# Turning the softmax tiles of a two-layer kernel on TensorE, with the query tiles in reverse order

### What is the reference?

```python
# x: (16, 2048, 1024) float32
def block0(x):                       # linear attention
    q, k, v = phi(q), phi(k), v      # of x @ w_qkv.T, phi = elu + 1, 16 heads of 64
    S += k[:, None] * v[None, :];  z += k          # token by token
    out = (S applied to q) / max(z . q, 1e-6)
    return out @ w_out.T
def block1(x):                       # softmax attention and feed-forward over 512 chosen tokens
    _, idx = jax.lax.top_k(x @ w_router, 512)
    h = rmsnorm(x_sel, g1);  q, k, v = h @ W_qkv.T
    att = softmax(where(causal, q k / sqrt(64), -inf));  o = att v
    x_attn = o @ W_out.T
    h2 = rmsnorm(x_sel + x_attn, g2)
    x_ff = silu(h2 @ W1.T) * (h2 @ W2.T) @ W3.T    # DFF = 2730
    return x.at[idx].set(x_sel + x_attn + x_ff)
x = x + layernorm(block0(layernorm(x)))
x = x + layernorm(block1(layernorm(x)))
```

### Which lines change?

All 64 units become `"p"` groups on TensorE, with their copy on VectorE; the DMA turns and their semaphores go. `unit(u)` gives the query tiles from 3 down to 0, and `row_of` maps the order of work to the rows of the selected tokens. The 16 key and query groups of the second batch are spread over 26 steps instead of 20, and its value groups over 8 steps instead of 4; the first weighted sums of the batch wait for the first half of the values only. At the start, the mask of the first tile goes ahead of the ninth tile's statistics, the sixth tile's statistics go behind the first block's phi, and tiles 4 to 8 of x are loaded behind other weights. Lines where `row_of` only replaces an index are left out.

```diff
--- before.py
+++ after.py
@@ -47,13 +47,12 @@
 W2_AT = (17, 20, 23, 26, 30, 33, 36, 39, 41, 45, 47)
 SEL_QK = [("qk", 9, 8 * half + pair) for pair in range(8) for half in range(2)]
-PE_TURNS = range(8)
 SEL_V = [("v", t, hf) for t in range(32, 36) for hf in range(2)]
 
 
 def step_groups(u):
 
-    r = [("p", u - 2)] if u - 2 in PE_TURNS else []
+    r = [("p", u - 2)] if u >= 2 else []
     r += [("o", 0, qt) for qt in range(4) if OP0[qt] - 1 == u]
     r += [("o", 1, qt) for qt in range(2) if OP1[qt] - 1 == u]
@@ -62,9 +61,11 @@
     if 7 <= u < 11:
         r += [("t", 29 + u, 0), ("t", 29 + u, 1)]
-    r += [SEL_QK[i] for i in range(16) if 11 + i * 20 // 16 == u]
+    r += [SEL_QK[i] for i in range(16) if 11 + i * 26 // 16 == u]
     if 32 <= u < 36:
-        r += [("v", 4 + u, 0), ("v", 4 + u, 1)]
+        r += [("v", 4 + u, 0)]
+    if 36 <= u < 40:
+        r += [("v", u, 1)]
     r += [("u", 0, c) for c in range(17) if 44 + c * 20 // 17 == u]
     for qt in range(4):
@@ -76,7 +77,8 @@
 
 def tail_groups():
-    r = [("op", 1, 2, 0), ("op", 1, 2, 1), ("o", 1, 3), ("u", 0, 17), ("op", 1, 3, 0),
+    r = [("p", 62), ("p", 63)]
+    r += [("op", 1, 2, 0), ("op", 1, 2, 1), ("o", 1, 3), ("u", 0, 17), ("op", 1, 3, 0),
          ("op", 1, 3, 1), ("u", 0, 18), ("u", 0, 19), ("h", 1, 2), ("u", 0, 20),
          ("u", 0, 21), ("h", 1, 3)]
@@ -126,13 +128,13 @@
 
 
-def dma_turns(u):
-
-    return sum(1 for w in range(u % LAG, u + 1, LAG) if w not in PE_TURNS)
-
-
 def unit(u):
-    return u // 32, (u % 32) // 8, u % 8
+    return u // 32, 3 - (u % 32) // 8, u % 8
+
+
+def row_of(b, i):
+
+    return 4 * b + 3 - i
 
 
...
@@ -402,11 +403,11 @@
         def sync_program(e):
             def load_x(m):
-                if 4 <= m < 7:
-                    e.wait_ge(s_wqk[3 * m - 4], 16)
-                elif 7 <= m < 9:
+                if 4 <= m < 6:
+                    e.wait_ge(s_wqk[4 * m - 6], 16)
+                elif 6 <= m < 8:
                     e.wait_ge(s_wv[0], 16)
-                elif 9 <= m < 11:
+                elif 8 <= m < 11:
                     e.wait_ge(s_wv[1], 16)
                 if 8 <= m < 11:
@@ -469,22 +470,10 @@
                     store_row(n - 2)
 
-            def turn_p(u):
-                b, qt, pair = unit(u)
-                e.wait_ge(s_exp, u + 1)
-                e.wait_ge(s_pv, u - LAG + 1)
-                e.dma_start_transpose(
-                    pt[b][u % LAG].ap(0, (128, 2 * (qt + 1)), (1, 128)),
-                    pb[b][u % LAG].c(0, 256 * (qt + 1))).then_inc(s_pT[u % LAG], 16)
-
-            for u in range(NU):
-                if u < 2:
-                    store_row(30 + u)
-                if u not in PE_TURNS:
-                    turn_p(u)
-                if u == 2:
-                    e.wait_ge(s_sc, 32)
-                    e.dma_start(out=g2bc.c(0, 1024), in_=g2_in[:, :]).then_inc(s_fc, 16)
+            for m in range(30, 32):
+                store_row(m)
+            e.wait_ge(s_sc, 32)
+            e.dma_start(out=g2bc.c(0, 1024), in_=g2_in[:, :]).then_inc(s_fc, 16)
             for i in range(3):
                 e.wait_ge(s_ost[i], 16 * (11 if i < 2 else 10))
...
@@ -972,21 +962,24 @@
             for i, key in enumerate(START_QK):
                 phi(key)
-                if i in (11, 14):
-                    x_stats(4 + (i - 11) // 3)
-                if i in (12, 15):
-                    x_shift(4 + (i - 12) // 3)
+                if i == 11:
+                    x_stats(4)
+                if i == 12:
+                    x_shift(4)
+            x_stats(5)
+            x_shift(5)
             keep_turned(4)
             for m in range(6, 8):
                 x_stats(m)
                 x_shift(m)
                 keep_turned(m - 1)
             keep_turned(7)
-            x_stats(8)
             e.wait_ge(s_tri, 16)
             for n in range(NT):
                 groups = [k_ for k_ in period_groups(n) if k_ in PHI]
                 mask_A(n, 0)
+                if n == 0:
+                    x_stats(8)
                 if 25 <= n < 29:
                     keep_selected(n + 7)
...
@@ -1151,7 +1145,7 @@
                 if u >= 2:
                     row_max(u)
-                if u - 2 in PE_TURNS:
+                if u >= 2:
                     keep_turned_p(u - 2)
                 if 4 <= u < 8:
@@ -1171,6 +1165,8 @@
                     if key[0] == "u":
                         keep_up(key)
+            keep_turned_p(62)
+            keep_turned_p(63)
             weigh(22)
             weigh(23)
...
@@ -1423,10 +1419,8 @@
                 if u < LAG:
                     e.wait_ge(s_x1, 32)
-                elif u - LAG in PE_TURNS:
+                else:
                     e.wait_ge(s_g, GI[("p", u - LAG)] + 1)
-                else:
-                    e.wait_ge(s_pT[u % LAG], 16 * dma_turns(u - LAG))
                 k = (u % 4) * 2
                 for i in range(2):
...
@@ -1506,7 +1501,7 @@
                 if key[0] == "op" and key[3] == 1:
                     rms(1, key[2])
-                if key[0] != "op":
+                if key[0] not in ("op", "p"):
                     evict(key)
             def own_row(k):
@@ -1837,13 +1832,12 @@
                 k = 3 * (u // 8) + pair // 3
                 dst, a = sum_bank[k % 2], (pair % 3) * 130
-                if u in PE_TURNS:
-                    wait_evicted(e, ("p", u))
-                else:
-                    e.wait_ge(s_pT[u % LAG], 16 * dma_turns(u))
+                wait_evicted(e, ("p", u))
                 if u % 32 == 0:
+                    wait_evicted(e, ("v", 35 + 4 * b, 0))
+                    e.wait_ge(s_vones, b + 1)
+                if u % 32 == 4:
                     wait_evicted(e, ("v", 35 + 4 * b, 1))
-                    e.wait_ge(s_vones, b + 1)
                 if k == 0:
                     e.wait_ge(s_Sbd, 30)
@@ -1893,8 +1887,10 @@
                     weighted(u - LAG)
             for u in range(NU - LAG, NU):
+                if u < NU - 2:
+                    group(("p", u + 2))
                 weighted(u)
-            for key in tail_groups():
+            for key in tail_groups()[2:]:
                 group(key)
             e.wait_ge(s_w3, 16 * 7)
```

More of the change, by code:

```diff
@@ L353, in build_program @@
             sem("s_fden"), sem("s_fon"))
-        s_pT = [sem(f"s_pT{i}") for i in range(LAG)]
         s_lg, s_rs, s_bs, s_y = sem("s_lg"), sem("s_rs"), sem("s_bs"), sem("s_y")
@@ L646, in gpsimd_program, with gather_y @@
             e.memset(v1.ap(64, (65, 64), (1, 1)), 1.0).then_inc(s_vones, 1)
-            def gather_y(k):
-                e.wait_ge(s_pv, Y_AT[k])
+            def gather_y(i):
+                k = row_of(i // 4, i % 4)
+                e.wait_ge(s_pv, Y_AT[i])
                 gather(r1, k, k, s_yr[k])
@@ L1099, in add_attn @@
                     e.wait_ge(s_g, GI[key] + 1)
-                    a = k * 1024 + hf * 512
+                    a = row_of(b, qt) * 1024 + hf * 512
                     e.tensor_tensor(r1.c(a, 512), r1.c(a, 512),
@@ L1115, in make_h2 @@
                     e.wait_ge(s_fc, 16)
-                e.scalar_tensor_tensor(h2[k % 2].c(0, 1024), r1.c(k * 1024, 1024), fr.c(0, 1),
+                e.scalar_tensor_tensor(h2[k % 2].c(0, 1024),
+                                       r1.c(row_of(b, qt) * 1024, 1024), fr.c(0, 1),
                                        g2bc.c(0, 1024), ALU.mult, ALU.mult
@@ L1305, in evict @@
                         e.wait_ge(s_g, GI[("v", 35 + 4 * b, 1)] + 1)
-                    e.copy(xlnT.ap(b * 4096 + qt * 128, (512, 8), (1, 128)),
+                    e.copy(xlnT.ap((row_of(b, qt) % 4) * 128 + b * 4096, (512, 8), (1, 128)),
                            src.bitcast(BF16)[:, 0:1024].rearrange(
@@ L1443, in sel_roots, with y_row @@
                              ).then_inc(s_rs, 1)
-            def y_row(k):
-                b = k // 4
+            def y_row(i):
+                b, k = i // 4, row_of(i // 4, i % 4)
                 e.wait_ge(s_bs, b + 1)
@@ L1458, in rms @@
                     e.wait_ge(s_g, GI[("h", (k - 2) // 4, (k - 2) % 4)] + 1)
-                flg.up(e.activation(h2[k % 2].c(0, 1024), r1.c(k * 1024, 1024), ACT.Square,
+                flg.up(e.activation(h2[k % 2].c(0, 1024),
+                                    r1.c(row_of(b, qt) * 1024, 1024), ACT.Square,
                                     accum_out=ss.c(0, 1)))
```

### What does the profiler show before the change?

One profiled execution on the slowest core, in us unless ns is written; L12 is line 12 of the kernel. 1 busy time (PEld: TensorE's weight loads), 2 busy tenths in 40 slices (PEclk: granted clock), 3 DMA queues, 4 the chain that ended last, 5 costly groups with the idle time before them and its releaser, 6 DMA issues.

```text
span 1089.6 us, 22506 instructions; the slowest of 8 cores (1076.7 to 1089.6 us)
## 1 busy us (share of the span) xinstructions
PE 981.0 (90%) x6772; PEld 485.3 (45%) x6772; DVE 685.0 (63%) x1530; ACT 572.1 (53%) x1198; POOL 252.4 (23%) x599
## 2 busy tenths in 40 slices
PE   4989999999999999999989876889498799999994
PEld 2444545555455544554444433444244344444441
DVE  3447888888888998887877667353366310442443
ACT  3656767666676666756454335575445243332331
POOL 3000423324233232333344240000010030140101
PEclk9989999999999999999999986999698899999997
DMA  8996545455454554434759326597776279561111
GB/s 163 196 206 151 138 120 127 126 120 144 108 128 126 119 127 106 108 98 117 142 112 166 87 87 122 110 111 134 108 120 107 39 115 168 84 147 55 48 50 58
DMA packets 133333, 127.89 MB, mean 117 GB/s; under 512 B 103862, under 2 KB 104502, under 8 KB 132576
## 3 DMA queue, kind: packets, MB, share of 16 engines
q1 hardware_dynamic: 114384, 75.88, 30.4%
q0 software_dynamic: 18256, 50.33, 24.9%
q10 hardware_dynamic: 576, 0.24, 0.2%
HBM read 114.37 MB, written 20.97 MB: 124 GB/s over the span
## 4 chain that ended last, share of the span: by engine, by line
PE 71%; DVE 8%; DMA 8%; issue 6%; ACT 4%; POOL 2%; DVEq 0%; POOLq 0%; ACTq 0%; SPq 0%
PE pj L1564 18%; PE pj L1630 14%; PE pj L1572 10%; PE pOO L1660 9%; PE pj L1614 3%; DMA arena<-av 3%; PE pj L1908 3%; DMA arena<-arena 3%; PE pXY L1647 2%; PE pOO L1908 2%; PE pXY L1908 2%; PE pOO L1719 1%; DMA arena<-out,arena 1%; DVE arena L779 1%; PE pOO L1686 1%
## 5 line engine op out<-in xcount | busy, mean ns | idle before, releaser
L1564 PE MATMUL pj<-arena 128*128 128x512 bf16 x1280 | 301.1, 385 | 9.5 <-ACT arena L1299 5.0
L1564 PEld LDWEIGHTS pj<-arena 128*128 128x128 bf16 x1280 | 121.0, 99 | 149.3 <-issue 18.8
L1630 PE MATMUL pj<-arena 128*128 128x512 bf16 (+1 forms) x704 | 160.1, 386 | 5.4 <-DVE arena L1108 2.1
L1572 PE MATMUL pj<-arena 128*128 128x512 bf16 x640 | 150.2, 380 | 1.1 <-DMA arena<-av 1.0
L1660 PE MATMUL pOO<-arena 128*128 128x512 bf16 x512 | 123.0, 384 | 2.9 <-ACT arena L1341 2.9
L1630 PEld LDWEIGHTS pj<-arena 128*128 128x128 bf16 (+1 forms) x704 | 68.4, 99 | 88.2 <-issue 12.9
L779 DVE TENSOR_TENSOR arena<-pXY,arena 128x512 bf16<-128x512 f32 x128 | 82.1, 683 | 40.3 <-PE pXY L1647 39.6
L768 DVE SCALAR_TENSOR_TENSOR arena<-arena 128x512 bf16<-128x512 f32 x128 | 85.3, 684 | 21.8 <-ACT arena L1270 21.8
L1572 PEld LDWEIGHTS pj<-arena 128*128 128x128 bf16 x640 | 60.7, 98 | 67.5 <-issue 2.0
L1188 DVE TENSOR_TENSOR arena<-arena 128x512 bf16<-128x512 f32 (+1 forms) x44 | 30.4, 694 | 90.8 <-ACT arena L1318 90.8
L1269 ACT ACTIVATE arena<-pj 128x512 f32<-128x512 f32 x128 | 76.0, 594 | 20.3 <-PE pj L1564 19.6
(11 more groups left out here) (204 smaller groups left out, 1559.8 us busy)
## 6 DMA issues: line engine op xcount, KB each, us to landing
arena<-x_in SPq DMA_DIRECT2D x64, 512.0 KB, 4.6
out<-arena SPq DMA_DIRECT2D x32, 512.0 KB, 3.1
arena<-w POOLq DMA_DIRECT2D x23, 256.0 KB, 5.2
arena<-w POOLq DMA_DIRECT2D x10, 512.0 KB, 7.0
arena<-w POOLq DMA_DIRECT2D x5, 1024.0 KB, 22.8
arena<-aqk POOLq DMA_DIRECT2D x16, 256.0 KB, 12.8
arena<-fqk POOLq DMA_DIRECT2D x16, 256.0 KB, 7.2
arena<-av POOLq DMA_DIRECT2D x2, 1024.0 KB, 35.7
```

What stands on the lines that cost most here:

```text
L1564: r = e.matmul(dst[:, 0:512], wa.c(key[2] * 1024 + k * 128, 128), xlnT.c(base + k * 512, 512), start=(k == 0), stop=(k == 7))
L1572: r = e.matmul(dst[:, 0:512], xlnT.c(base + k * 512 + (key[1] % 4) * 128, 128), wa.c(16384 + key[2] * 4096 + k * 512, 512), start=(k == 0) ...
L1630: r = e.matmul(dst[0:m, 0:512], src.c(a + k * m, m), xlnT.c(b * 4096 + k * 512, 512), start=(k == 0), stop=(k == 7))
```

### What were the times without the change?

| what | value |
| --- | --- |
| time, median of 3 runs | 1097.76 us (1091.82 to 1102.67) |
| the profiled execution's own time | 1091.16 us |
| its span, slowest core | 1089.6 us |
| spans of the 8 cores | 1076.7 to 1089.6 us |
| TensorE matmul busy | 981.0 us, 90% |
| VectorE busy | 685.0 us, 63% |
| ScalarE busy | 572.1 us, 53% |
| GpSimd busy | 252.4 us, 23% |
| mean granted TensorE clock of the slowest core | 0.960 |
| DMA moved | 127.89 MB in 133333 packets, 103862 of them under 512 B |

### What did the forecast say?

TensorE was taken to bound the softmax stage, loosely. Transposes 25.5, less DMA stalls 13.9, clock 12, filled idle time 10 and start 2, gave about -12 us: 1085 us, range 1069 to 1104.

### Faster or slower?

The kernel now needs 0.85% more time.

The kernel became slower: 1103.78 us median against 1094.39 us, 23 runs each, ratio 1.0085 with a 95% interval of 1.0061 to 1.0109. Runs in which one die fell to a far lower clock (up to 1248 us), and the few others over 1.5% above the fastest run of their kernel, are left out of the ratios.

What follows compares the result with a forecast made beforehand.

Steps and rivals of the forecast that it cites:

- VectorE's idle half holds the copies: Softmax stage: 56 more VectorE copies, at most 43 us, fit in its idle half (busy 111.8 of 220 us).
- The term of 10 us for filled idle time: Softmax stage: of 33 us other TensorE idle time, transposes on awaited exponentials and shorter batch-end units fill 10 us.
- The price of the transposes: Softmax stage: 304 added 128x128 transposes on TensorE at 84 ns each cost about 25.5 us.
- The clock did recover: Softmax stage: steadier work holds TensorE's clock, mean 0.86, giving back 12 us, half of 24 us.
- The DMA stalls: Softmax stage: TensorE's stalls on DMA transposes, 9.4 and 4.5 us, are removed, 13.9 us.
- The start: Kernel start: of TensorE's 3.4 us wait for the first masked scores, about 2 us come back.
- The strongest way to the other side: Softmax stage: clock stays near 0.86, idle unfilled; 30 us transposes against 16 us removed waits, about 1111 us; slower by over 1%: 0.16.

### Why was the prediction wrong?

Forecast were about 12 us less, 1085 us in a range of 1069 to 1104, with even chances for faster by over 1%; measured is +0.85% (0.61 to 1.09%), some 9 us more. The median of 1103.8 us lies just inside the edge of the range; the direction was wrong. Below, the stage is the softmax stage from the first row maximum to the last softmax output, and lengths and waits are means over the eight cores where no core is named.

**The main cause of the slowdown is the copy out of PSUM that each turn on TensorE brings with it.** In the kernel after, the stage is 13.7 us longer than before (232.8 against 219.1 us). TensorE waited 16.1 us in it for these copies, against 1.3 us before. With all transposes kept, but VectorE's copy replaced by an instruction of the same length that reads SBUF, so that the next group no longer waited for the PSUM bank, the stage was 7.0 us shorter (225.8 us) and the time came level with before (ratio 1.0002, 0.9965 to 1.0039). With that instruction cut to 2 columns as well, another 3.8 us came off. So 10.8 of the 13.7 us hang on the copy, 7.0 of them on the held bank. The order in which the two were taken away is part of that split.

The time rose by 9 us and not by 13.7 us, as it is that of the slowest core. Before, the cores with the longest DMA waits had the longest stages (212.4 to 224.7 us), and these lost least: on core 1, the slowest, the stage went from 223.9 to 233.2 us.

**The step that failed: VectorE's idle half holds the copies.** The prediction weighed 56 more copies against VectorE's busy share of the stage (111.8 of 220 us) and then gave them no price at all. Their busy time was indeed no trouble by that measure: all 64 came to 30.8 us, under the 43 us allowed for the 56 new ones, and VectorE's busy share of the stage of core 1 rose only from 52 to 60%. But a copy has a place in VectorE's program, behind the row maxima (up to 1.23 us) of a unit two further on, and it holds one of only two banks that all projections use. The waits for these copies rose by 14.8 us, more than the 10.8 us of DMA waits that the change took away. A busy share cannot show such a wait; the order of the program and the ring of banks can.

**The term of 10 us for filled idle time failed with it.** The prediction had TensorE's idle time fall by the 13.9 us of DMA stalls and by 10 us that transposes and shorter units would fill. It fell by 4.4 us in all, by 7.4 us on core 1, from which the prediction was worked out. The other waits did shrink as hoped (for ScalarE by 6.6 us), but the new waits took it back.

**The price of the transposes was right as work and wrong as time.** Forecast were 25.5 us for 304 transposes, and TensorE's work at full clock (busy time times granted clock) rose by 23.8 us. As time it cost little: with 256 of the 320 transposes left out and the copies kept, the stage stayed at 233.0 us. With the bank not held, VectorE's instruction cut to 2 columns (150 ns each) and every transpose kept, the stage was 222.0 us, 2.9 us over before. That is the net of 22 us more work against 6.2 us less lost to the clock and 12.8 us less idle time. So the trade the prediction described, transposes against DMA stalls, came out about even, not 12 us ahead. A kernel with neither copies nor transposes was not run, so how much the transposes cost once the copies are out of the way stays open.

**The clock did recover, by less than was counted.** The granted clock over 640 to 860 us of core 1 rose from 0.86 to 0.92, a mean between the levels of 1.2 and 2.4 GHz. The loss to it on core 1 fell from 20.8 to 13.3 us, so 7.5 us came back where 12 us were forecast; in the mean of the cores it fell from 18.3 to 12.5 us, by 5.8 us.

**The DMA stalls** were priced right: the 13.9 us were those of the slowest core, and no wait for DMA was left in the stage. The mean of the eight cores is 10.8 us (6.6 to 14.2).

**The start gave nothing.** The wait for the first mask was forecast to give 2 us. On core 1 it fell from 3.4 to 1.8 us, but the first mask itself began no earlier, at 71.2 instead of 70.9 us in the mean of the cores.

**The strongest way to the other side**, 1111 us by a clock that stays low and idle time that isn't filled, had the direction and nearly the size, and by half its reason: the idle time was indeed not filled. But the clock rose, and leaving 256 transposes out did not help, so the sum that gave its size is not what happened.

Neither the reversed order nor the spread made the slowdown. With the turns alone, in the old order, the time was already 1.0074 (1.0045 to 1.0103) of before, and the stage 235.8 us. Reversing the order then gave 5.5 us back in the stage, and the wider spread, together with the new start, cost 2.5 us.

The Trainium skill, "VectorE: DVE Perf Modes", section Rules for kernel authors, says to transpose 128x128 on TensorE if a PSUM destination is OK, and by the DMA crossbar otherwise. Here that condition decided: leaving 256 of 320 transposes out gave 0 us, and 10.8 of the 13.7 us hung on the copy that the PSUM destination calls for.

### What carries over to other kernels?

Price a transfer that moves from DMA to TensorE as three things: the transposes, the copy out of PSUM, and how long the bank is held, which is counted from the matmul to the end of the copy in the copying engine's own program order. Before a group is added to a small ring of banks, ask which group comes next on its bank and what stands in front of the eviction; here it was row maxima, which themselves wait for TensorE's scores, and the ring stalled for 16.1 us although VectorE was busy only 60% of the stage. And when work is taken from the busiest engine and the time doesn't move, as with the transposes here, that engine's own work is not what sets the time.

### What did the runs show of the hardware?

- A 128x128 bf16 transpose on TensorE cost 84 ns in rows of 8 (56 in 4.7 us) and 93 ns in the mean of rows of 2 to 8 (320 in 29.6 us). With one transpose alone in each unit, 64 of them were busy 14.7 us, 230 ns each, so the further 256 cost only (29.6 - 14.7)/256 = 58 ns each. The Trainium skill, "VectorE: DVE Perf Modes", section The three transpose paths, gives 390 ns for one such block on TensorE; this trace has 230 ns for one alone, and in a row a quarter of the 390.
- A bf16 copy from PSUM on VectorE took 282, 415, 548 and 682 ns for 256, 512, 768 and 1024 columns: 0.52 ns a column and about 149 ns beside them, by the first and the last; a copy of 128 columns took 215 ns, as that sum gives. A copy of 512 float32 columns from PSUM took 689 ns before. If the same 149 ns stand beside it, that is 1.05 ns a column, twice as much as for bf16.
- With the 56 DMA transposes gone, the ten 512 KB weight loads landed in 5.3 us instead of 7.0 us in the median and the five of 1024 KB in 23.0 instead of 22.8 us (the slowest core's page of each kernel).
